# Layer 0 by pairs of heads, with queries and weighted values in 64-column products

**Trace summary.** The page is one execution under the profiler, slowest core; times in us unless marked ns, Lnnn a source line. Parts: engine busy times, 40 slices in busy tenths (PEclk is TensorE's granted clock), DMA queues, the critical chain, the costliest instruction groups (busy, mean ns, idle before and its releaser), DMA issues.

```text
span 428.1 us, 8061 instructions; the slowest of 8 cores (422.7 to 428.1 us)
## 1 busy us (share of the span) xinstructions
PE 408.0 (95%) x2915; PEld 357.7 (84%) x2915; DVE 256.0 (60%) x566; ACT 229.6 (54%) x564; POOL 83.2 (19%) x142
## 2 busy tenths in 40 slices
PE   6987999999999999999999999999999999899897
PEld 6866998999997889988999989997767987666796
DVE  2656666666677655665765754583693572787521
ACT  4535365464576365545544753473495562798310
POOL 1702232322234031432322321001001201000000
PEclk9998999999999999999999999999999999999999
DMA  6999954343463254443334423479622389800000
GB/s 180 222 323 334 318 191 153 122 155 127 142 225 117 100 172 135 136 149 122 101 123 136 184 100 109 158 257 314 223 100 41 137 275 271 305 2 2 2 0 23
DMA packets 15255, 67.26 MB, mean 157 GB/s; under 512 B 1720, under 2 KB 2424, under 8 KB 8944
## 3 DMA queue, kind: packets, MB, share of 16 engines
q1 hardware_dynamic: 10770, 58.77, 41.3%
q10 hardware_dynamic: 4446, 7.97, 6.3%
HBM read 66.50 MB, written 0.23 MB: 156 GB/s over the span
## 4 chain that ended last, share of the span: by engine, by line
PE 82%; DMA 6%; ACT 4%; DVE 3%; issue 2%; SPq 1%; POOL 1%; ACTq 0%; DVEq 0%
PE bank_proj L251 11%; PE bank_proj L250 11%; PE bank_proj L252 11%; PE bank_proj L616 6%; PE bank_o L648 5%; DMA raw<-in_block 4%; PE bank_x L250 4%; PE bank_x L252 3%; PE bank_x L251 3%; PE bank_o L678 3%; PE bank_s L678 3%; PE bank_t L633 2%; PE bank_o L789 2%; ACT ps L1089 2%; PE bank_s L769 2%; PE bank_t L769 2%
## 5 line engine op out<-in xcount | busy, mean ns | idle before, releaser
L1192 DVE TENSOR_TENSOR piece_low<-raw,piece_high 128x512 fp32r<-128x512 f32 x100 | 71.4, 737 | 9.0 <-ACT piece_high L927 9.0
L1585 POOL TENSOR_SCALAR p<-p,rinv 112x376 f32<-112x376 f32 x32 | 39.3, 1228 | 167.8 <-DVE rinv L1292 167.8
L927 ACT CAST piece_high<-raw 128x512 fp32r<-128x512 f32 x100 | 59.4, 619 | 5.3 <-DMA raw<-in_block 5.0
L250 PE MATMUL bank_proj<-ctxT_high,piece_high 128*128 128x376 f32 (+1 forms) x144 | 48.7, 338 | 2.2 <-DVE ctxT_low L1298 1.7
L251 PE MATMUL bank_proj<-ctxT_low,piece_high 128*128 128x376 f32 (+1 forms) x144 | 48.4, 336 | 0.0
L252 PE MATMUL bank_proj<-ctxT_high,piece_low 128*128 128x376 f32 (+1 forms) x144 | 48.4, 336 | 0.0
L250 PE MATMUL bank_proj<-vblock_high,ctxT_high 128*126 128x512 f32 (+1 forms) x120 | 46.9, 390 | 0.4 <-DVE vblock_low L1192 0.4
L251 PE MATMUL bank_proj<-vblock_low,ctxT_high 128*126 128x512 f32 (+1 forms) x120 | 46.5, 387 | 0.0
L252 PE MATMUL bank_proj<-vblock_high,ctxT_low 128*126 128x512 f32 (+1 forms) x120 | 46.4, 387 | 0.0
L965 ACT ACTIVATE kT_high<-bank_proj,cols 128x375 fp32r<-128x375 f32 x32 | 18.3, 573 | 39.4 <-PE bank_proj L252 39.4
L1192 DVE TENSOR_TENSOR vblock_low<-raw,vblock_high 128x512 fp32r<-128x512 f32 x38 | 31.4, 833 | 11.7 <-ACT vblock_high L927 11.7
(11 more groups left out here) (236 smaller groups left out, 863.3 us busy)
## 6 DMA issues: line engine op xcount, KB each, us to landing
raw<-in_block SPq DMA_DIRECT2D x32, 1024.0 KB, 5.7
qraw<-in_qw ACTq DMA_DIRECT2D x29, 256.0 KB, 3.0
raw<-in_m0up SPq DMA_DIRECT2D x4, 1024.0 KB, 5.1
raw<-in_m1up SPq DMA_DIRECT2D x4, 1024.0 KB, 8.0
raw<-in_block SPq DMA_DIRECT2D x8, 256.0 KB, 4.4
row<-in_rows SPq DMA_DIRECT2D x8, 224.0 KB, 11.3
raw<-in_l1q SPq DMA_DIRECT2D x1, 1024.0 KB, 10.1
raw<-in_l1kl SPq DMA_DIRECT2D x1, 1024.0 KB, 6.6
```

The costliest lines, as they stand in the source:

```text
L250: pe.matmul(out, sh, mh, start=first, stop=False)
L927: nc.scalar.copy(split_piece(u)[0], raw_piece(u)).then_inc(w_high, 1)
L1192: nc.vector.tensor_tensor(low, raw_piece(u), high, ALU.subtract).then_inc(w_split, 1)
L1585: nc.gpsimd.tensor_scalar(p[:, n % 2, 0:SKB], p[:, n % 2, 0:SKB], rinv[:, n % 2:n % 2 + 1], None, ALU.mult).then_inc(p_normed, 1)
```

**Old kernel.**

| | before |
|---|---|
| time, median of 3 runs | 428.63 us (428.23 to 429.04) |
| profiled execution, its own time | 430.02 us |
| its span, slowest core / fastest core | 428.1 / 422.7 us |
| granted TensorE clock, by core | 0.992 to 1.000 |
| busy PE (TensorE) | 408.0 us, 95% of the span |
| busy PEld (weight loads, overlap PE) | 357.7 us, 84% |
| busy DVE (VectorE) / ACT (ScalarE) | 256.0 us, 60% / 229.6 us, 54% |
| busy POOL (GpSimd) | 83.2 us, 19% |
| PE in the chain that ended last | 82% |
| DMA in that chain | 6% |

**Task.**

```python
def _cross_attention(q_in, kv_in, wq, bq, wk, bk, wv, bv, wo, bo, bias_k, bias_v):
    qh = (q_in @ wq + bq).reshape(b, q_len, H, K)          # Q
    kh = (kv_in @ wk + bk).reshape(b, t, H, K)             # K
    vh = (kv_in @ wv + bv).reshape(b, t, H, K)             # V
    kh = concatenate([kh, bias_k]); vh = concatenate([vh, bias_v])
    logits = einsum('bqhk,bthk->bhqt', qh, kh) / sqrt(K)   # S
    weights = softmax(logits)                              # R, then T turns them
    ctx = einsum('bhqt,bthk->bqhk', weights, vh)           # A
    return ctx.reshape(b, q_len, H * K) @ wo + bo          # W

x = x + _cross_attention(layer_norm(x), context, ...)      # heads 0 to 15
x = x + _cross_attention(layer_norm(x), context, ...)      # heads 16 to 31
x = x + mlp(layer_norm(x))
```

**Patch.** Heads come in pairs. Both scores S stand together, then the values and keys with the transposes and output products among them, then both Q and both A. In the last pair of each attention the A and W of its heads are in another order, and the normalisation for the second attention has one V tile less behind it. Q and A, which were one matmul of 128 stationary columns, become two of 64 columns each, one for each half of the output partitions. ScalarE takes the first A of a pair only once both are done.

```diff
+def together(n):
+    return n % H0 < H0 - 2
...
 def _work():
     o = [("K", 0), ("K", 1), ("LN", 0)] + [("V", 0, t) for t in range(KT)] + [("N", 0), ("Q", 0), ("Q", 1)]
-    for n in range(NHEAD):
+    for n in range(0, NHEAD, 2):
         quad, j = divmod(n, QH)
         h = n % H0
+        o += [("S", n), ("S", n + 1), ("R", n), ("R", n + 1)]
+        if together(n):
+            tiles = [("V", quad + 1, t) for t in ((2,) if j else (0, 1))] if (quad + 1) % (H0 // QH) else []
+            o += tiles[:1] + [("K", n + 2), ("T", n)] + tiles[1:] + [("K", n + 3)]
+            if h:
+                o += [("W", n - 2), ("W", n - 1)]
+            o += [("T", n + 1), ("Q", n + 2), ("Q", n + 3), ("A", n), ("A", n + 1)]
+            continue
         more = n + 2 < NHEAD
         fill = [("V", quad + 1, t) if more else ("L1V", t) for t in range(KT)]
...
-        if h == H0 - 1:
-            o += [("T", n), ("W", n - 1), ("A", n)]
-            if more:
-                o += [("W", n), ("LN", 1), ("K", n + 2), fill[1], ("N", 1), fill[2], ("Q", n + 1), ("Q", n + 2)]
-            else:
-                o += [fill[2], ("W", n)]
+        o += [fill[0]] + ([("K", n + 2)] if more else []) + [("T", n), fill[1], ("A", n), ("T", n + 1), ("W", n - 2),
+                                                             ("W", n - 1), ("A", n + 1), ("W", n), ("W", n + 1)]
+        if more:
+            o += [("LN", 1), ("K", n + 3), fill[2], ("N", 1), ("Q", n + 2), ("Q", n + 3)]
+        else:
+            o.append(fill[2])
...
+def by_columns(pe, out, stationary, moving, first, last):
+    for r in range(P // 64):
+        rows = slice(64 * r, 64 * (r + 1))
+        mm = pe.matmul(out[rows, :], stationary[:, rows], moving, start=first, stop=last)
+    return mm
...
                 def Q(n):
...
-                        mm = pe.matmul(unit_bank(("Q", n))[:, 0:SQ], qraw[:, n % QRING, k * P:(k + 1) * P], feature(k),
-                                       start=(k == 0), stop=(k == C - 1))
+                        mm = by_columns(pe, unit_bank(("Q", n))[:, 0:SQ], qraw[:, n % QRING, k * P:(k + 1) * P],
+                                        feature(k), k == 0, k == C - 1)
...
                 def A(n):
...
-                    if n:
+                    if n == 0:
+                        pe.wait_ge(brow_out, 2)
+                    elif n % 2 == 0 or not together(n):
                         pe.wait_ge(o_out, n)
-                    else:
-                        pe.wait_ge(brow_out, 2)
                     for t in range(KT):
-                        mm = pe.matmul(obank[:, j * SQ:(j + 1) * SQ], v[:, quad % 2, t, j * P:(j + 1) * P],
-                                       pt[:, n % 2, t, :], start=(t == 0), stop=(t == KT - 1))
+                        mm = by_columns(pe, obank[:, j * SQ:(j + 1) * SQ], v[:, quad % 2, t, j * P:(j + 1) * P],
+                                        pt[:, n % 2, t, :], t == 0, t == KT - 1)
...
                 def A(n):
-                    act.wait_ge(a_done, n + 1)
+                    act.wait_ge(a_done, n + 2 if together(n) and n % 2 == 0 else n + 1)
+                    if n % 2 and together(n):
+                        act.wait_ge(o_out, n)
```

**Outcome.** Run time went up by 0.78%.

The changed kernel is slower: 431.91 us (431.86 to 432.56) against 428.79 us (428.23 to 429.04) for the kernel before on the same chip. The medians are 3.1 us apart; the ratio is 1.0078, with a 95% interval of 1.0061 to 1.0096.

The account below looks back on a forecast made before the run. TensorE was taken to bound the two attentions. The terms -2.2 (order), 0 (columns), +1.6 and +0.9 (new waits) and -1.5 (waits gone) made -1.2 us, so 427.4 us, between 423.8 and 431.2.

Parts of the forecast that it names:

- the pair order saves 2.2 us: In each of 16 pairs, slow split-product starts behind plain float32 matmuls fall from four to two, 0.07 us each: 2.2 us less.
- the narrow products gain 0.2 us a pair and give 0.2 us back: In Q and A on 64 columns, narrower loads gain what the changes of shape cost: about nothing, within 3 us either way.
- the strongest way to the other side: Each of 32 changes between 128 and 64 columns empties the array for 0.2 us: 6.4 us against 3 us gained, 431 us.
- heads 12 and 28 wait 0.8 us each for the normalised weights: Without a V tile, only S and K, some 2.7 us, cover the 3.5 us to normalised weights: 1.6 us more in all.
- the query behind the second normalisation waits 0.9 us: Q behind the second normalisation has no V tile ahead of it, so it waits about 0.9 us more.
- the waits of W for its low part go: On TensorE, the waits of W for its low part, 1.2 us, mostly go: 1.0 us less.
- 0.5 us of smaller ones: Smaller waits of TensorE, not named one by one, also go: 0.5 us less.

**Why the prediction was wrong.**

The forecast was a gain of 1.2 us (427.4 us); the change cost 3.1 us (431.9 us, ratio 1.0078), outside the range given. The main cause of the measured outcome is the wait of TensorE for the softmax weights in the two pairs of heads that have no value tile to project, heads 12 and 28: each pair became 1.2 us longer (10.23 us to 11.42 us), 2.4 us in all. With only their transposes put behind the second key projection, both pairs went back to 10.27 us and the ratio to the kernel before fell from 1.0078 to 1.0030 (429.84 us).

Point by point:

- **The forecast that the pair order saves 2.2 us by having two fewer handovers from plain float32 matmuls to split products, 0.07 us each.** This is the step that failed outright. The slow first product did go (464 ns to 409 ns), and no time came of it: a query followed by another plain product costs 0.89 us from start to start, one followed by a split product 0.83 us. The 0.07 us at the start of the one had been taken from the end of the other. With the pair order alone, all products on 128 columns, an ordinary pair lasted 13.10 us, not less than the 13.03 us before, and the kernel took 434.28 us (ratio 1.0145).
- **The forecast that the narrow products gain 0.2 us a pair and give 0.2 us back at the changes of shape, nothing in all.** The net was nearly so, but both parts were sized too small. The interval of a full-width product fell from 0.111 us to 0.096 us, which is 28 x 0.015 = 0.4 us in a pair. Some 0.3 us of it went at the changes: 0.09 us before the first narrow query (0.38 us against 0.29 us), and 0.15 us behind the last narrow weighted value (0.19 us to the next start against 0.04 us), with the rest at the first records of the stretch. So they win 0.12 us in an ordinary pair (13.10 us to 12.98 us), some 1.7 us in 14 pairs. In the two last pairs each weighted value stands alone, and there the narrow form lost 0.14 us, four times. That changes of shape were the loss, the strongest way to the other side that the prediction named, did not hold either. It does hold in the old order, with one weighted value and one query at a time: there 64 columns alone cost 4 us (432.85 us, ratio 1.0100). The Trainium skill says in TensorEngine Tiling (Array Packing), section Key Properties, that a change of tiling mode drains TensorE, and that different tiles can work in parallel. The trace agrees with both: the 0.09 us before the first narrow query and the 0.19 us behind the last narrow weighted value, and 32 narrow records in 1.58 us where 16 wide ones take 1.78 us.
- **The forecast that heads 12 and 28 wait 0.8 us each for the normalised weights.** The mechanism was right, the size too small by a third: 1.2 us each. The chain from the last score product to the normalised weights was taken as in the old order, 3.5 us. In the pair order both weighted values stand right in front of the scores, so that VectorE still has their low parts to make when the scores are done, and the maximum comes 0.4 us later: 3.9 us. That the low part is what delays it is read from the order of VectorE's work in the trace, not tested by a run.
- **The forecast that the query behind the second normalisation waits 0.9 us.** It did, 1.0 us idle. With a value tile put back behind it this pair was 0.69 us shorter.
- **The forecast that the waits of W for its low part go, 1.0 us, and 0.5 us of smaller ones.** The 1.2 us of W did go on TensorE. Of the smaller ones nothing went: 0.3 us for the normalised weights and 0.5 us for a query stand in the changed kernel, where 0.3 us and 0.3 us stood before.
- **Not foreseen: the two query loads that ScalarE issues next to each other.** The second issue took up to 1.50 us in place of 0.33 us on four of the eight cores, and the second query of the pair was evicted as much later; those cores lost up to 1.2 us from head 2 to the end. With the second load issued behind the exponential, every issue took 0.35 us or less, and all eight cores needed 383.4 to 383.5 us instead of 383.6 to 384.9 us. What that is worth in the time of the kernel was not shown by itself. Between the kernel with only the transposes moved (429.84 us) and the one with the loads and the single products repaired as well (428.27 us) lie 1.6 us, of which the single products account for 0.6 us.
- **Not foreseen: the end of the second attention.** From the score of head 30 to the end the changed kernel needs 0.4 us more with one weighted value less to make, so about 1.1 us more for the same work. Of it 0.3 us are the two single narrow products and 0.3 us a wait for the normalised weights; the rest lies in the spacing of the value tiles and output products, and no run takes it apart.

The measured change, on the least delayed cores: the ten ordinary pairs of heads 2 to 10 and 18 to 26 gained 0.5 us together. Heads 12 and 28 lost 2.35 us. The start of the first attention lost 0.3 us and the end of the second 1.1 us, with the one weighted value (0.65 us) that the pair order moves from the end to the start set off in both. From head 14 to head 18 the kernel gained 0.2 us: there the waits of W (1.2 us idle) and one for the normalised weights (0.3 us) went, and the wait for the features (1.0 us idle), the two single products (0.3 us) and the query load (0.3 us) came. Together that is 3.0 us by these rounded figures, where 2.9 us were seen, and up to 1.2 us more came on other cores. With the transposes, the query loads and the single products all repaired, the kernel took 428.27 us, 0.9989 times the time before (0.9976 to 1.0002). Pairs and narrow products by themselves are thus worth almost nothing here, and the waits that the order brought are most of the loss.

Why the second issue takes longer, and only on some cores, no run shows. Every long issue in the eight traces, 79 of them, began 0.41 to 0.56 us behind the end of the one before, and none of the 1280 that stood further apart was long. But 353 close ones were short too, so closeness is needed in all that was seen, and does not suffice.

**What to carry to other kernels.**

A longer record at the start of a group is not a cost until the distance from the start before it to the start after it says so; measure both sides of a handover. When steps are put together in pairs, look at the pair with the least filler, and count the chain that must be covered anew, with everything that the in-order engines now have in front of it. Narrow column products pay when they are visited rarely and for long: here 28 full-width products' worth of records at a time won 0.12 us, 14 lost 0.11 us, and 6 lost 0.14 us.

**What the runs showed of the hardware.**

- Two products on 64 columns each that stream the same data took 1.58 us for two queries, and 1.78 us as full-width products: the interval of a full-width equivalent fell from 0.111 us to 0.096 us. Entering the narrow shape cost about 0.09 us, both behind transposes (0.38 us against 0.29 us) and behind split products (0.26 us against 0.17 us). Leaving it for a score product cost about 0.15 us: 0.19 us from the last narrow record to the next start, and 0.04 us from the last wide one.
- A DMA issue on ScalarE can take 1.50 us in place of 0.33 us when another ended 0.4 us ahead of it, and blocks the engine's work behind it for as long. It showed on cores 0, 3, 4 and 6 of the profiled execution, on others in other kernels with the same order (cores 1, 2, 4, 5 and 6 with the transposes moved), and in the old order with 64 columns where two queries meet (up to 1.03 us, cores 0, 1, 3, 5 and 6). Issues 2.7 us or more apart took 0.37 us at most.
- A plain float32 product that is followed by a split product hands over 0.07 us earlier than to another plain one (a query takes 0.83 us and 0.89 us to the next start), and the first split product then takes 0.07 us longer (464 ns against 393 ns). Where this belongs inside the engine, the trace does not say.
